# Row spread by its load, sums by turns, halved squares, a new call sequence, and the second tap of three x tiles by ScalarE and GpSimd

**Profile.** How to read it: one execution, slowest core, us unless ns; L and a number is a source line. 1 busy time by engine, 2 the same in 40 slices (tenths; PEclk the granted TensorE clock), 3 DMA queues, 4 the chain that set the end, 5 groups by cost and what they waited for, 6 DMA issues and landing times.

```text
span 78.0 us, 1461 instructions; the slowest of 8 cores (74.6 to 78.0 us)
## 1 busy us (share of the span) xinstructions
PE 70.9 (91%) x522; PEld 60.8 (78%) x522; DVE 62.2 (80%) x133; ACT 50.5 (65%) x97; POOL 28.5 (37%) x48
## 2 busy tenths in 40 slices
PE   4995889999999996699999999999999999999940
PEld 4994677978877684457799796899799999999930
DVE  3358893994999999999999999899898694297430
ACT  5001576327989949999996199995356995787000
POOL 6532203992650098000530355045005207601920
PEclk9999999957999999999999999999999999999999
DMA  0969999995000000000000000000000000000033
GB/s 0 226 85 257 279 344 317 282 321 193 12 4 0 0 0 0 0 0 0 0 0 13 0 0 0 0 0 8 0 0 0 0 0 8 0 0 0 16 126 131
DMA packets 2905, 5.11 MB, mean 66 GB/s; under 512 B 337, under 2 KB 2130, under 8 KB 2642
## 3 DMA queue, kind: packets, MB, share of 16 engines
q1 hardware_dynamic: 2898, 5.02, 22.4%
HBM read 4.50 MB, written 0.52 MB: 64 GB/s over the span
## 4 chain that ended last, share of the span: by engine, by line
PE 66%; DVE 18%; DMA 6%; ACT 2%; issue 1%; POOL 1%; DVEq 1%; SPq 1%
DVE xbc L1053 10%; PE ps_d L798 9%; PE ps_z L785 8%; DMA xin<-x 6%; PE ps_m L868 5%; PE ps_d L804 4%; PE ps_m L754 4%; PE ps_z L854 4%; PE ps_d L641 4%; PE ps_m L854 2%; PE ps_s L824 2%; PE ps_t L726 2%; PE ps_m L757 2%; DVE dA_rows L1028 2%; PE ps_z L868 2%; PE ps_t L854 2%
## 5 line engine op out<-in xcount | busy, mean ns | idle before, releaser
L1053 DVE SCALAR_TENSOR_TENSOR xbc<-ps_m,params,xbc 128x510 f32<-128x510 f32 (+2 forms) x12 | 8.4, 738 | 1.2 <-ACT xbc L443 1.2
L798 PE MATMUL ps_d<-wout,yg 128*128 128x256 f32 x32 | 7.8, 386 | 0.0
L342 POOL TENSOR_TENSOR xdt<-x_tok,dt 128x512 f32<-128x512 f32 x3 | 3.9, 1299 | 10.3 <-ACT x_tok L475 10.3
L798 PEld LDWEIGHTS ps_d<-wout,yg 128*128 128x128 f32 x32 | 5.8, 190 | 1.1 <-DVE yg L1073 0.2
L626 PE MATMUL ps_d<-unread 128*128 128x128 f32 x32 | 5.7, 359 | 1.1 <-DVE unread L1148 1.1
L626 PEld LDWEIGHTS ps_d<-unread 128*128 128x128 f32 x32 | 5.5, 271 | 1.1 <-DVE unread L1148 1.1
L347 POOL TENSOR_TENSOR rstd_y<-rstd_y,minus_half 128x1 f32<-128x1 f32 x4 | 2.3, 584 | 10.7 <-DVE rstd_y L1078 10.7
L785 PE MATMUL ps_z<-gmat,xdt 128*64 128x128 f32 x96 | 6.2, 278 | 0.0
L754 PE MATMUL ps_m<-cs_heads,cs_s 128*128 128x512 f32 x10 | 4.6, 521 | 1.4 <-DVE cs_s L1044 1.4
L785 PEld LDWEIGHTS ps_z<-gmat,xdt 128*64 128x64 f32 x96 | 5.3, 136 | 0.6 <-issue 0.6
L328 POOL TENSOR_TENSOR rstd<-rstd,minus_half 128x1 f32<-128x1 f32 (+1 forms) x6 | 3.7, 618 | 5.3 <-DVE rstd L965 5.3
(11 more groups left out here) (188 smaller groups left out, 235.5 us busy)
## 6 DMA issues: line engine op xcount, KB each, us to landing
up_raw<-up_q SPq DMA_DIRECT2D x1, 1024.0 KB, 11.6
dn_raw<-down_q SPq DMA_DIRECT2D x1, 1024.0 KB, 13.9
xin<-x SPq DMA_DIRECT2D x2, 256.0 KB, 4.0
wx<-w_x SPq DMA_DIRECT2D x1, 512.0 KB, 7.3
wz<-w_z SPq DMA_DIRECT2D x1, 512.0 KB, 9.2
wout<-w_out SPq DMA_DIRECT2D x1, 512.0 KB, 14.6
out<-outb SPq DMA_DIRECT2D x4, 128.0 KB, 1.9
wx<-w_x SPq DMA_DIRECT2D x1, 264.0 KB, 5.6
```

What stands on the lines that cost most here:

```text
L342: pool.tensor_tensor(heads(xdt[:, c, :]), heads(x_tok[:, c % 2, :]), per_head(dt[:, hs(c)], HEAD), ALU.mult).then_inc(xdt_ok[c], 1)
L798: pe.matmul(ps_out, yg[:, c % 2, k * P:(k + 1) * P], wout[:, k, :], start=(k == 0), stop=(k == KI - 1))
L1053: dve.scalar_tensor_tensor(a[:, :, back:], p[:, :, 0:SEQ - back], cw[:, j, TAPS - 1 - back:TAPS - back], a[:, :, back:], ALU.mult, ALU.add ...
```

**Old kernel.**

- time, median of 2 runs: 79.37 us (78.74 to 79.99)
- profiled execution: 79.68 us, span of its slowest core 78.0 us
- busy, share of the span: TensorE 91%, VectorE 80%, ScalarE 65%, GpSimd 37%
- chain that ended last: TensorE 66%, VectorE 18%, DMA 6%, ScalarE 2%
- row product and copies: TensorE L651 from 12.73 us, 0.72 us; ScalarE L524 0.40 us
- projections at the granted clock 0.50: 15.3 to 18.1 us
- GpSimd scales w_out, L389: from 20.55 us, 1.90 us
- GpSimd multiplies 128x512, L342: 1.30 us each
- ScalarE, 31.8 to 40.5 us: 8.67 us busy of 8.70
- VectorE, 40.5 to 49.3 us: 8.58 us busy of 8.80

**Reference program.**

```
xn  = layernorm(x)                                  # 16 x 256 tokens, 256 wide
z, xBC, dt_raw = split(xn @ W_in.T)                 # 512, 768 (B and C 128 each, x 512), 8
xBC = silu(conv_b + sum_k xBC[t - 3 + k] * conv_w[:, k])     # four taps, causal in each sequence
dt  = softplus(dt_raw + dt_bias);  dA = -exp(A_log) * dt
y   = sum over s <= t of (C_t . B_s) exp(cs_t - cs_s) dt_s x_s  + D_param * x_t   # cs: running sum of dA
yg  = y * silu(z)
x1  = x + (yg * rsqrt(mean(yg^2) + eps) * rms_w) @ W_out.T
h   = gelu(layernorm(x1) @ grid4(up) + up_bias)     # 1024 wide
out = x1 + h @ grid4(down) + down_bias
```

**Modification.**

- The row is loaded into all 128 partitions at once by its DMA; the product and the copy are gone.
- B and C are projected one after the other, with the dt projection between; the products of the running sums alternate between the sequences.
- For x tiles 3, 4 and 5 the tap with the oldest token is no longer a pass of VectorE: ScalarE writes the bank times its weight into `tap_b`, and GpSimd adds that, shifted, to `xbc`. VectorE makes two passes over these tiles, and what waited for three (silu, the next tile in the bank, the decay) waits for two. `dt_in` waits for the row's load, the running sums no longer wait for the copy.
- For token tiles 0, 1 and 2, GpSimd adds the halves of the squares, and TensorE sums two pieces and not four.
- The calls of all engines stand in a new order; `scale_out` moves behind `spread_cs` and `chunk_in(1)`.

```diff
-WARM_UP = 12
+WARM_UP = 14
+SHARED = (3, 4, 5)
...
+def convs(j):
+
+    return TAPS - 2 if j in SHARED else TAPS - 1
...
-            sp.dma_start(row_in[:, :], rows.unsqueeze(0)).then_inc(ld_rows, 16)
+            sp.dma_start(spread[:, :], rows.partition_broadcast(P)).then_inc(ld_rows, 16)
...
+            def add_squares(c):
+                pool.wait_ge(sq, c + 1)
+                if c:
+                    pool.wait_ge(outp, c)
+                pool.tensor_tensor(ysq_two[:, :], ysq[:, 0:D_INNER // 2], ysq[:, D_INNER // 2:], ALU.add).then_inc(sq_two, 1)
...
+            def add_tap(j):
+
+                i = SHARED.index(j)
+                pool.wait_ge(first_tap, i + 1)
+                a, b = by_sequence(xbc[:, j, :]), by_sequence(tap_b[:, i, :])
+                pool.tensor_tensor(a[:, :, TAPS - 1:], a[:, :, TAPS - 1:], b[:, :, 0:SEQ - TAPS + 1],
+                                   ALU.add).then_inc(tap_in[i], 1)
...
-            scale_out()
+            add_tap(3)
+            add_tap(5)
+            add_tap(4)
             spread_cs(0)
             spread_cs(1)
             chunk_in(1)
+            scale_out()
+            add_squares(0)
             rstd_gated(0)
             chunk_in(2)
+            add_squares(1)
             rstd_gated(1)
             rstd_norm(1, 0)
             chunk_in(3)
+            add_squares(2)
             rstd_gated(2)
             rstd_norm(1, 1)
             rstd_gated(3)
...
             split_low(pool, 0, 2)
             residual_bias(0)
             residual_bias(1)
+            residual_bias(2)
             split_low(pool, 1, 3, 0)
+            residual_bias(3)
...
+                if j in SHARED:
+                    act.activation(tap_b[:, SHARED.index(j), :], ps_x[j % 4][:, :], ACT.Copy,
+                                   scale=cw[:, j, 0:1]).then_inc(first_tap, 1)
 
             def silu_x(j):
-                act.wait_ge(conv[j], TAPS - 1)
+                act.wait_ge(conv[j], convs(j))
...
-            def keep_rows():
-                act.wait_ge(rows_out, 1)
-                act.activation(a_exp_b[:, :], ps_rows[:, HEADS:2 * HEADS], ACT.Exp).then_inc(a_exp, 1)
-                act.activation(spread[:, :], ps_rows, ACT.Copy).then_inc(rows_kept, 1)
+            def exp_a():
+                act.wait_ge(ld_rows, 16)
+                act.activation(a_exp_b[:, :], spread[:, HEADS:2 * HEADS], ACT.Exp).then_inc(a_exp, 1)
...
             nc.scalar.preload_act_table_set("natural_log_exp_and_others")
+            round_xn(0)
             round_bc()
-            round_xn(0)
             round_xn(1)
             round_x(0)
             round_x(1)
             taps(0)
             taps(1)
-            keep_rows()
+            exp_a()
             dt_magnitude()
             taps(2)
             dt_log()
             table("silu_and_others")
-            silu_x(0)
             taps(3)
             taps(4)
             taps(5)
+            silu_x(0)
             silu_x(1)
             round_cs()
+            silu_z(0)
             q_abs(0)
-            silu_z(0)
             silu_z(1)
             silu_x(2)
+            silu_z(2)
             silu_x(3)
-            silu_z(2)
             silu_x(4)
             silu_z(3)
             silu_x(5)
             table("natural_log_exp_and_others")
             chunk_decay(0)
+            chunk_turned(1)
             seed(0)
             chunk_decay(1)
             chunk_decay(2)
-            chunk_turned(1)
+            chunk_turned(2)
+            squares(0)
             seed(1)
-            squares(0)
+            chunk_decay(3)
+            chunk_turned(3)
             q_abs(1)
-            chunk_decay(3)
-            chunk_turned(2)
             squares(1)
             chunk_decay(4)
             seed(2)
+            chunk_decay(5)
+            squares(2)
             seed(3)
-            chunk_decay(5)
-            chunk_turned(3)
-            squares(2)
-            keep_weights(0)
             table("gelu_apprx_tanh_and_others")
             split_x2(0)
+            keep_weights(0)
+            split_x2(1)
+            keep_weights(1)
             squares(3)
-            keep_weights(1)
-            split_x2(1)
             keep_weights(2)
             hidden(0, 0)
             round_hidden(0, 0)
+            hidden(0, 1)
             split_x2(2)
-            hidden(0, 1)
             keep_weights(3)
             hidden(0, 2)
             split_x2(3)
...
-            def spread_rows():
-
-                pe.wait_ge(ld_rows, 16)
-                pe.wait_ge(const_step, 9)
-                pe.matmul(ps_rows, tri[0:1, :], row_in[:, :], start=True, stop=True).then_inc(rows_out, 1)
...
-                for s in range(SEQS):
-                    for i, (c, mask) in enumerate(((0, tri), (1, tri), (0, after))):
+
+                for i, (c, mask) in enumerate(((0, tri), (1, tri), (0, after))):
+                    for s in range(SEQS):
...
+                pieces, parts = (ysq, KI) if c == TILES - 1 else (ysq_two, KI // 2)
+                pe.wait_ge(sq if c == TILES - 1 else sq_two, c + 1)
+                for k in range(parts):
+                    last = pe.matmul(ps_ssq, pieces[:, tok(k)], tri[:, P - 1:P], start=(k == 0), stop=(k == parts - 1))
...
             pe.wait_ge(unread_in, 1)
             stay_warm(WARM_UP)
             pe.wait_ge(const_step, 8)
+            turn_tile(0, 0, ps_xn, xnT)
+            turn_tile(0, 1, ps_xn, xnT)
             stay_warm(2)
             stay_warm(2)
-            turn_tile(0, 0, ps_xn, xnT)
-            turn_tile(0, 1, ps_xn, xnT)
             turn_tile(0, 2, ps_xn, xnT)
             turn_tile(0, 3, ps_xn, xnT)
-            in_bc_high(0)
-            in_bc_high(1)
-            in_bc_low(0)
-            in_bc_low(1)
-            spread_rows()
+            bc_high(C_TILE, 0)
+            bc_high(B_TILE, 0)
             in_dt(0)
+            bc_high(B_TILE, 1)
+            bc_low(B_TILE, 0)
+            bc_low(B_TILE, 1)
+            bc_high(C_TILE, 1)
+            bc_low(C_TILE, 0)
+            bc_low(C_TILE, 1)
             in_dt(1)
             in_x(2)
             in_x(3)
             in_x(4)
             in_x(5)
+            in_z(0)
             running_sums()
-            in_z(0)
             in_z(1)
             in_z(2)
             in_z(3)
...
             chunk_turn(0)
             open_y(0)
             open_y(1)
+            chunk_turn(1)
             chunk_decay(1)
             chunk_decay(2)
-            chunk_turn(1)
+            chunk_turn(2)
             chunk_y(0)
             chunk_cb(1)
             chunk_decay(3)
             out_proj(0)
             square_sum(0)
+            chunk_turn(3)
             chunk_y(1)
+            chunk_decay(4)
             open_y(2)
-            chunk_decay(4)
-            chunk_turn(2)
-            open_y(3)
+            turn_weights(0)
             out_proj(1)
             square_sum(1)
             chunk_decay(5)
             chunk_y(2)
-            chunk_turn(3)
-            turn_weights(0)
+            open_y(3)
             out_proj(2)
             square_sum(2)
             turn_x2(0)
...
             turn_weights(2)
             ffn_up(0, 0)
             ffn_up(0, 1)
+            turn_weights(3)
             turn_x2(2)
-            turn_weights(3)
             ffn_up(0, 2)
             ffn_up(0, 3)
             turn_x2(3)
...
             ffn_up(1, 1)
             ffn_up(1, 2)
             ffn_up(1, 3)
+            ffn_down(0, 2)
+            ffn_down(0, 3)
             ffn_down(1, 0)
             ffn_down(1, 1)
-            ffn_down(0, 2)
-            ffn_down(0, 3)
             ffn_down(1, 2)
             ffn_down(1, 3, 0)
             ffn_down(1, 3, 1)
...
+                    if j in SHARED:
+                        dve.wait_ge(tap_in[SHARED.index(j)], 1)
+                    else:
+                        dve.wait_ge(tap, j + 1)
...
             aggregate(0, 2)
+            normalise(0, 0, xin)
             aggregate(0, 3)
+            normalise(0, 1, xin)
             add_eps(0, 1)
-            normalise(0, 0, xin)
-            normalise(0, 1, xin)
             normalise(0, 2, xin)
             normalise(0, 3, xin)
+            low_xn(0)
             low_bc()
-            low_xn(0)
             low_xn(1)
             low_x(0)
             low_x(1)
             convolve(0, 1)
-            convolve(1, 1)
             convolve(0, 2)
             dt_in()
+            convolve(1, 1)
+            convolve(0, 3)
             convolve(1, 2)
-            convolve(0, 3)
             negate_a()
             convolve(1, 3)
+            q_odd(0)
             convolve(2, 1)
             convolve(2, 2)
             dA_by_row()
-            q_odd(0)
+            q_odd(1)
+            convolve(2, 3)
+            convolve(3, 1)
+            cs_by_row()
+            cs_operands()
+            cs_weights(0)
+            convolve(3, 2)
             convolve(4, 1)
-            convolve(3, 1)
+            convolve(5, 1)
             convolve(4, 2)
```

(109 more changed lines are left out.)

**After the run.** Change in run time: +2.9%.

The changed kernel took 81.79 us (median of 11 runs, 81.12 to 84.25) against 80.25 us for the kernel before on the same chips (10 runs): slower, at 1.029 of it, 95% interval 1.022 to 1.036. Executions in which one die ran plainly slower than the other, or which took over 1.5% longer than the kernel's fastest, are left out of that ratio and of the times given for the experiments, and the profiled execution, 83.05 us with a slowest span of 81.3 us, is one of these.

What follows compares the result with a forecast made beforehand. VectorE's convolution passes, with ScalarE almost as full, were taken to bound the kernel until 31.8 us, then TensorE without gaps. 79.4 - 0.5 (first stretch) - 1.2 (square sums) - 0.4 (moved turns of x) = 77.3 us, range 75.4 to 79.3.

Steps and rivals of the forecast that it cites:

- the way it named for a slower kernel: GpSimd's passes and ScalarE's queue delay running sums and tiles 4, 5; TensorE loses clock: 81 us; slower by over 2%: 0.12.
- ScalarE as the new limit: Until 31.8 us, three added ScalarE passes of 773 ns, 2.3 us, make 14.3 us of work for the 13.7 us it had.
- Its head start of 1 to 1.5 us on the x tiles: ScalarE starts the x tiles that much sooner, as TensorE's row product and wait are gone and B and C end apart.
- That it would cancel nearly all of VectorE's gain: First stretch: VectorE done 2 to 3 us earlier, but ScalarE's last silu about where it came; 0.5 us counted.
- The scaling of w_out beside the small subtraction: First stretch: moving GpSimd's scaling away from a subtraction of 1.84 us, against 0.21 us for two like it, saves 1.6 us.
- the "two like it" at 0.21 us: Yardstick for the small subtraction beside GpSimd's scaling of w_out: it took 1.84 us where these took 0.21 us.
- Halved squares: Second stretch: TensorE loses half of three square sums of 0.79 us each, 3 x 0.4 = 1.2 us.
- 1.6 were counted: TensorE's second stretch: 1.2 us from halved square sums, 0.4 us from two turns of x moved before the first y product.

**Why the prediction was wrong.**

77.3 us was forecast, faster; 81.79 us was measured, and the ratio to the kernel before is 1.029 (1.022 to 1.036), slower. The main cause is the new load of the row, together with the rest of the change, as the same load in the kernel before cost next to nothing. Its 128 partitions all read the same 1,088 bytes of DRAM; on four of eight cores this held the DMA queue so long that the second weight matrix, wz, behind it, was taken up at 14.8 to 15.4 us in place of 12.4 to 13.1. With the row read once and spread by TensorE as before, all else as changed, the kernel took 78.1 to 78.8 us; with the row read from 128 copies, the same bytes and packets, 78.0 to 78.8 us. Both lie inside the forecast range. Step by step:

**The load was left out of the sum. This is the step that failed.** The prediction counted the row's product and copy as gone from TensorE and ScalarE, and never priced what replaced them. Its range began and ended without it, and the way it named for a slower kernel, ScalarE's longer queue and GpSimd's added work, was another. The end of that way came true, with the running sums and tiles 4 and 5 late, TensorE idle and at half clock, and 81 us; that its number fits is luck, since the cause it named was not the one that set it off. With the old load put back the median fell from 81.5 to 78.2 us.

**The delay grows on its way.** From the slowest core against a prompt one: wz 2.9 us late, the logarithm of dt 3.8, the last silu of x 5.0, the first product of y 6.5. The first 0.9 us come from a small addition of GpSimd that took 1.24 us beside VectorE's int16 pass of 1.86 us, and 0.25 us alone. The rest comes with TensorE, busy 1.37 us of 4 and then at half clock until 36 us. A late core with only 3 us at half clock (29 to 32 us) is 2.3 us late with wz, 3.2 with the logarithm, and 3.8 at the end, so most of the price does not need the long stretch. In the kernel before, the same load held the queue on four cores too and cost next to nothing in all: 79.36 against 79.11 us, one run each. These cores lost some 2 us (spans of 76.9 to 77.7 us), three of them with the clock granted in full from 20 to 40 us and one at 0.91, and that made them no slower than a core which falls to half clock at 15.3 to 18.1 us in the kernel before (core 0 of the profiled execution, 78.0 us). Which part of the change takes this reserve away was not found. With the three shared taps back on VectorE and the new load in place it took 81.2 to 82.1 us, but there VectorE is the limit, so this does not clear the taps. With the old load as well, so that only the order, the halved squares and the moved scaling were new, it took 80.4 us, 1.015 (1.002 to 1.029) of the kernel before, where the forecast counted these as gains.

**ScalarE as the new limit: right.** The prediction said that its three added passes would fill it; on a prompt core it is busy 13.66 of 13.7 us from 18.1 us on, against 12.0 on the slowest core before. The passes took 0.68 to 0.71 us each, where 0.77 was counted. Its head start of 1 to 1.5 us on the x tiles depends on the core it is measured from: its first pass over them starts at 15.7 us on a prompt core, against 18.1 us on the slowest core before, where TensorE was at half clock, and 16.1 us on core 3 before, where it was not. **That it would cancel nearly all of VectorE's gain: wrong where wz is prompt.** With the row loaded into one partition again, the kernel took 80.4 us with the taps on VectorE and 78.1 to 78.8 us with them shared, so they earn about 2.2 us beside the same load and order; part of that is clock, since the slower of the two falls to 0.57 to 0.63 of it from 32 to 36 us on five cores. Against the best cores of the kernel before nothing was won, though: last silu of x at 27.9 to 28.0 us there, 28.7 at the earliest now.

**The scaling of w_out beside the small subtraction: right.** The subtraction took 0.22 us once the scaling was elsewhere, against 1.84 us. The Trainium skill ("SBUF — State Buffer", section "Who interferes with whom") says that a VectorE instruction with two SBUF inputs contends with a GpSimd instruction that reads SBUF. The trace agrees: the 1.84 us began at 20.69 us, with GpSimd's scaling running from 20.55 to 22.45 us, and the 0.22 us has no such neighbour. The yardstick was chosen by luck, though: the "two like it" at 0.21 us are two passes of another kind, with one tile as input. What the 1.6 us are worth in the kernel's time was not measured by itself.

**Halved squares: right in themselves, most of it given back.** A sum takes 0.34 us in place of 0.79, three times. But from the first product of y to the first of the feed-forward block TensorE took 22.67 us against 23.2, a gain of 0.5 us where 1.6 were counted: TensorE now waits 0.77 us for VectorE's gate of the third token tile, where a turn of x and the first turn of the weights stood before and were moved ahead.

**The slowest core is what counts.** The prediction was built on the slowest core of one execution, with 2.8 us of it at half clock. The cores at nearly full clock (0.99 and more) spanned 74.6 to 75.5 us before and 75.3 to 75.6 us after.

**What to carry to other kernels.**

Price a transfer by what stands behind it in the queue, and by its addresses: 128 reads of one address made the weights behind them 2 to 3 us late on half the cores, 128 copies in DRAM cost nothing that shows here, and a row read once and spread by a product costs TensorE 0.65 us. When the cores of one execution differ by 5 us in groups that cut across the dies, follow one core of each group to the first instruction that starts apart. And in a queue that runs in order, do not put a short step that others wait for behind work on a late load, but look first at what stands behind that work in its turn: when GpSimd's steps for dt were moved ahead of its split of wz, ScalarE's wait of 3.85 us for dt went and one of 3.5 us for the running sums came, behind the late split.

**What the runs showed of the hardware that was not expected.**

- 128 reads of one DRAM address by a core's 16 DMA engines are slow on some cores and not on others: the engines were as busy (1.06 and 0.97 of the window) at 85 GB/s as at 274 GB/s with copies. In each of the four kernels with this load (the changed one, the kernel before with it, the one with dt moved ahead, the one with the taps back on VectorE) the profiled execution has exactly four cores at 75 to 129 GB/s from 8 to 10 us, and always one of each pair 0/1, 2/3, 4/5, 6/7, while the other of the pair moves 227 to 356. Which one it is changes from kernel to kernel: cores 0, 2, 5, 6 twice, then 0, 3, 4, 7 and 0, 3, 5, 6. Why one of each pair, the runs do not show. The Trainium skill ("DMA: Bandwidth & Descriptors", section "Rules for kernel authors") says that a source may repeat in one DMA, a broadcast. The load of the changed kernel is such a broadcast, and the 2 to 3 us above are its price here.
- TensorE's clock fell to half on core 2 after a stretch with waits (busy 1.37 us of the 4 from 25 us on), but in the kernel before it fell on core 0 at 15.3 us right behind narrow products for dt that the profile counts as busy throughout, 2.50 of 2.5 us. A busy share in the profile did not tell where the clock would go.
